# Two-layer transformer block on 8 cores: attention units ordered by token half, and the experts of the first half placed between the attention bursts of the second

## The chip, the cores and the metric

The kernel runs on the 8 cores of one Trainium2 chip. Each core computes one of 8 batch elements by itself; the cores exchange nothing. The metric is the device time of the slowest core, in microseconds (us).

## The reference, cut to what matters

Each core has 1024 tokens of width 256. Layer 0 (linear attention, a gelu network, and a narrow per-channel network) is not touched by the change. Layer 1 is softmax attention with 16 heads of width 16, followed by 8 experts that every token passes through, weighted by a small routing function of the token.

```python
q = x @ Wq + bq; latent = x @ Wl + bl; k = latent @ Wk + bk; v = latent @ Wv + bv
attn = softmax(einsum('bihd,bjhd->bhij', q, k) * SCALE)
out = einsum('bhij,bjhd->bihd', attn, v).reshape(B, S, D) @ Wo + bo
...
inh = sigmoid(x @ Wr / temperature)          # x: normalised residual, 8 experts
w = exp(-abs(inh - c) / 0.1) * in_zone        # fallback: top 2 of exp(-dist / 0.3)
...
gate = einsum('btd,edi->beti', x, Wg); up = einsum('btd,edi->beti', x, Wu)
out = weighted sum over experts of (silu(gate) * up) @ Wd
```

## The kernel before, in words

The program is written out by hand: each engine has its own instruction list, and semaphores join them. All products are made in float16 pairs (a high and a low part), three matmuls for each product.

**Attention.** The scores are made twice. A *row tile* has 128 query rows against 512 keys; VectorE reduces it to the row maxima (`row_max`). A *column tile* has 128 keys against 512 queries with the maximum already subtracted through extra rows of the operands; ScalarE takes its exponential. There are 8 *units* (`UNITS`), each of 4 heads (`g`, a group) and 512 queries (`ib`, the token half). A unit has 32 row tiles and 8 *bursts*; a burst is 4 column tiles (TensorE line L1291), 4 row tiles (L1229) and the 4 products with the values of the burst before (`values(n - 1)`, L1303, which carry the sums of the exponentials too). There are 64 bursts and 256 row tiles. The row tiles run ahead of the bursts by `AHEAD` = 38 tiles, so the last of them lie in burst 52. Bursts 53 to 63 have no row tiles.

**Banks.** PSUM has 8 banks. Row tiles go round banks 0, 1, 4, 5; column tiles round 2, 3, 7, and from burst 53 on round 2, 3, 7, 4, 5; the output of a unit gathers in bank 6. TensorE waits for the reader of a bank (VectorE for rows, ScalarE for columns) before it writes it again.

**Order of the units.** `g, ib = divmod(u, IB)`: the two token halves of a head group come one after the other. So neither half of the tokens has all its heads before unit 6 is done.

**After a unit,** ScalarE copies its output, VectorE transposes it in blocks and inverts the sums (`invert_sums`), GpSimd scales and splits it (`scale_outputs`), VectorE transposes it back (`turn_back`).

**Between attention and experts.** `out_attention` is the output projection (L1313), 16 matmuls of 256 columns for each pair of token tiles, two pairs in bursts 58 and 59, two after the bursts. `residual3` adds it to the stream and takes the statistics (L1712, L1427), `norm_aggr` and `norm_apply` normalise (L1434, L1446; GpSimd takes the power between them), TensorE transposes (L1069), ScalarE copies the high part (L846), VectorE makes the low part (`xT_los`, L1466).

**Experts.** `gate_up(j)` is 12 matmuls of 512 columns: the gate and the up product for one block of 128 hidden units of one expert and 512 tokens (32 of them). ScalarE takes silu, VectorE multiplies (`hidden`, L1721), ScalarE rounds to the high part (`hmoe_hi`), GpSimd makes the low part (L819). `down(e)` is 48 matmuls of 256 columns, and VectorE adds each result with its weight (`weigh`, L1817). The experts begin after burst 63. The routing is 28 small steps of VectorE (L1760 to L1806) with three exponentials of ScalarE, for all tokens at once, among the first gate products.

```python
for hh in range(GH):
    column_tile(n, hh)
    if row < UNITS * MAX_TILES:
        row_tile(row)
```

Of the kernel before, what the change touches and what calls it, by code (L numbers as in the profile page):

```python
# [61 lines left out]
ROW_BANK, COL_BANK, OUT_BANK = (0, 1, 4, 5), (2, 3, 7), 6  # L62
# [3 lines left out]
AHEAD = MAX_TILES + 6  # L66
CATCH_UP = 2

WD_AT = (2, 5) + tuple(BURSTS * e + 4 for e in range(1, EXPERTS - 1))

BLOCK = 32
INVERT_AFTER, SPREAD_AFTER = 2 * MAX_TILES + 20, 6
# [4 lines left out]
LATE_BURST, LATE_COL_BANK = 53, (4, 5)  # L77
EARLY_OUT = (58, 59)
ROUTER_BURST = 62

GATE_ORDER = [(e, i, m) for i in range(IB) for e in range(2) for m in range(ET)]
GATE_ORDER += [(e, i, m) for e in range(2, EXPERTS) for i in range(IB) for m in range(ET)]
HIDDEN_OF = [1 + max(j for j, (of, _, _) in enumerate(GATE_ORDER) if of == e) for e in range(EXPERTS)]

# [5 lines left out]
T_BANK = (4, 0, 0, 4, 0)  # L90
# [28 lines left out]
def build(nc, a, out):  # L119
# [3 lines left out]
    with ctx:  # L123
# [75 lines left out]
        def view(region, start, size, pattern, **kw):  # L199
# [11 lines left out]
                for k in range(2)]  # L211
# [22 lines left out]
        h_moe = [r2[:, 2048 * k:2048 * (k + 1)].bitcast(F16).rearrange("p (s m n) -> p s m n", s=2, m=ET)  # L234
                 for k in range(2)]
# [3 lines left out]
        oT = view(r3, 0, GROUPS * TOKENS, "p (g n) -> p g n", g=GROUPS)  # L239

        def o_parts(g, ib):

            return oT[:, g, ib * NB:ib * NB + NB // 2].bitcast(F16)

        moe_acc = view(r3, 0, TT * D, "p (t d) -> p t d", d=D)
        silu = view(r1, 0, 4 * NB, "p (s n) -> p s n", n=NB)
        pairs = [view(r3, 3072 + 512 * k, 512, "p (t e f) -> p t e f", e=EXPERTS, f=EXPERTS)
# [207 lines left out]

        def h_lo_is_done(n):
# [12 lines left out]
        def row_bank_of(n):  # L469
            return ROW_BANK[n % len(ROW_BANK)]  # L470
# [12 lines left out]
        def load_maxima(eng, u):  # L483

            g, ib = divmod(u, IB)
# [20 lines left out]
        for n in range(UNITS * MAX_TILES):  # L506
            row_before[n], last_in[row_bank_of(n)] = last_in.get(row_bank_of(n)), n

        col_turns = []
        for n in range(UNITS * BURSTS):
# [4 lines left out]
        first_late_turn = col_turns.index((exp_done, LATE_BURST * GH + 1))  # L517
        bank_of, turn_before, last_in = {}, {}, {}
        for k, turn in enumerate(col_turns):
            ring = COL_BANK if k < first_late_turn else COL_BANK + LATE_COL_BANK  # L520
            b = bank_of[turn] = ring[(k if k < first_late_turn else k - first_late_turn) % len(ring)]
            turn_before[turn], last_in[b] = last_in.get(b), turn
# [4 lines left out]
        def wait_for_col_bank(pe, turn):  # L527
# [3 lines left out]
            elif bank_of[turn] in LATE_COL_BANK:  # L531
                pe.wait_ge(rows_max_done, UNITS * MAX_TILES)
# [25 lines left out]
        def _(sp):  # L558
# [44 lines left out]
            sp.wait_ge(q1_lo_done, 3)  # L603
            load_group(sp, 0, "q", q_loaded[0], second_half)
# [4 lines left out]
            for g in (2, 3):  # L609
                load_group(sp, g, "q")  # L610
                load_group(sp, g, "k")

            for u in range(1, UNITS):
                sp.wait_ge(mT_done, u + 1)
                load_maxima(sp, u)
                if u + 1 < EXPERTS:
                    sp.wait_ge(split_d[u - 1].done, split_d[u - 1].done_at)
                    load_split(split_d[u + 1])

            for tp in range(4):  # L620
                sp.wait_ge(moe_done, (EXPERTS - 1) * TT + 2 * tp + 2)
# [6 lines left out]
        def _(pool):  # L628
# [177 lines left out]
            for u in range(UNITS):  # L806
                if u < UNITS - 2:
                    scale_outputs(pool, u)
                if u + 2 < EXPERTS:
                    lo_parts(split_d[u + 2])  # L810
            for s in range(2):
                rstds(NORM_ROUTER, s, 0)

            for e in range(EXPERTS):
                for j in range(4 * e, 4 * e + 4):
                    of, i, m = GATE_ORDER[j]
                    at = slice(i * NB, (i + 1) * NB)
# [6 lines left out]
        def _(act):  # L824
# [14 lines left out]
            def xT_his(n, i):  # L839

                at = slice(i * NB, (i + 1) * NB)
                for c in range(KC):
                    k = KC * i + c
                    if n not in gtmp:
                        act.wait_ge(xT_full, 4 * n + k + 1)
                        act.activation(xT[0][:, c, at], bank[T_BANK[n] + k][:], ACT.Copy).then_inc(xT_hi_done, 1)  # L846
                    elif c:

                        act.wait_ge(xT_full, 4 * n + k + 1)
                        for to in (xT[0][:, c, at], gtmp[n][:, k, :]):  # L850
                            act.activation(to, bank[T_BANK[n] + k][:], ACT.Identity, bias=beta[:, c:c + 1],
# [118 lines left out]
            def out_of_unit(u):  # L970
                g, ib = divmod(u, IB)
                act.wait_ge(av_done, BURSTS * (u + 1))

                if u in (0, GROUPS * IB // 2):
# [3 lines left out]
                act.activation(oT[:, g, ib * NB:(ib + 1) * NB], bank[OUT_BANK][:], ACT.Copy)\  # L978
# [7 lines left out]
            for n in range(UNITS * BURSTS):  # L986
                u, r = divmod(n, BURSTS)
                if n in WD_AT:
                    hi_part(split_d[WD_AT.index(n)])
                if r == BURSTS - 2 and u + 1 < UNITS:  # L990
                    maxima_to_rows(u + 1)
                for hh in range(GH):
                    tile = n * GH + hh
                    act.wait_ge(cols_full, tile + 1)
                    if n >= 2 and hh == 0:
                        act.wait_ge(av_done, n - 1)
                    act.activation(probs[:, tile % P_SLOTS, :], col_bank((exp_done, tile + 1))[:], ACT.Exp,  # L997
                                   scale=SCALE).then_inc(exp_done, 1)
                if r == 0 and u:
                    out_of_unit(u - 1)  # L1000
                if n == ROUTER_BURST:
                    xT_his(T_ROUTER, 0)
            out_of_unit(UNITS - 1)


            def silu_of(j):
                act.wait_ge(gate_full, j + 1)
                if j >= 4:
# [882 lines left out]
```

## Time and profile before

| | us |
|---|---|
| median of 3 runs | 500.81 (500.4 to 505.63) |
| the profiled execution, its own time | 500.33 |
| its span on the slowest core (core 1) | 498.6 (all cores 496.3 to 498.6) |
| PE / VectorE / ScalarE / GpSimd busy | 431.7 / 346.1 / 264.9 / 153.3 |
| granted TensorE clock, mean of the cores | 0.916 to 0.926 |

The busy times are sums over stages with different limits, so they do not by themselves say what a step costs. All times in the trace count from the start of the span. The first column tile starts at 185.98 us, the last products with values end near 358.77 us, and the experts run from there to the end.

### The profile page before, as it was taken

What the parts mean: (1) busy time and instruction counts of PE and PEld (TensorE: products, weight loads), DVE (VectorE), ACT (ScalarE), POOL (GpSimd) and SP (SyncE); (2) the same over time, 40 slices, a digit from 0 to 9 for tenths busy, and PEclk for the clock granted to TensorE, in tenths of its full rate; (3) what the DMA queues carried; (4) which work ended last, traced back from release to release, by engine and by line L of the source; (5) the groups of instructions that cost most, each with busy time, mean ns of one, the idle gap of its engine ahead of it and who ended that gap; (6) DMA issues with size and microseconds to landing.
All of it is one profiled execution on the core that took longest, in us unless ns stands there. A gap on an engine that the chain in (4) does not pass through costs nothing.

```text
span 498.6 us, 6924 instructions; the slowest of 8 cores (496.3 to 498.6 us)
## 1 busy us (share of the span) xinstructions
PE 431.7 (87%) x2588; PEld 199.8 (40%) x2588; DVE 346.1 (69%) x678; ACT 264.9 (53%) x470; POOL 153.3 (31%) x153
## 2 busy tenths in 40 slices
PE   1699699786587879988889888899898999999997
PEld 1348548365343211222222222223254655566656
DVE  5743748537885989999999999963474873444435
ACT  2664272744543215888887888897824323222240
POOL 3997538960413000020201102020032233222330
PEclk9989889978567755999999999999998999999999
DMA  7991000001001241000000000000000000000002
GB/s 217 303 244 46 0 2 1 0 1 42 1 7 33 76 103 38 23 2 22 1 24 2 23 22 1 24 2 2 1 0 1 1 0 1 0 3 1 0 1 84
DMA packets 16595, 16.92 MB, mean 34 GB/s; under 512 B 2865, under 2 KB 15026, under 8 KB 16562
## 3 DMA queue, kind: packets, MB, share of 16 engines
q1 hardware_dynamic: 16538, 16.47, 12.0%
q8 instruction: 20, 0.33, 0.3%
q14 instruction: 13, 0.11, 0.1%
q10 hardware_dynamic: 24, 0.02, 0.0%
HBM read 12.16 MB, written 1.05 MB: 26 GB/s over the span
## 4 chain that ended last, share of the span: by engine, by line
PE 45%; DVE 37%; ACT 6%; POOL 6%; issue 3%; DMA 1%; SPq 0%; ACTq 0%; DVEq 0%; POOLq 0%
PE bank L1055 29%; DVE row_max L1649 23%; PE bank L1229 4%; ACT r L997 3%; DVE r L1446 3%; PE bank L1303 2%; PE bank L1069 2%; PE bank L1291 2%; DVE r L1567 2%; POOL rstd L723 1%; PE bank L1313 1%; DVE xT L1466 1%; DVE bn L1427 1%; POOL k_stack L763 1%; POOL x_tok L758 1%
## 5 line engine op out<-in xcount | busy, mean ns | idle before, releaser
L1649 DVE TENSOR_REDUCE row_max<-bank 128x1 f32<-128x512 f32 x256 | 154.7, 678 | 5.3 <-PE bank L1229 5.3
L997 ACT ACTIVATE r<-bank 128x512 f32<-128x512 f32 x256 | 131.4, 607 | 25.3 <-PE bank L1291 25.2
L1229 PE MATMUL bank<-k_stack,q_stack 64*128 64x512 f16 x256 | 93.0, 426 | 7.8 <-DVE row_max L1649 3.8
L1291 PE MATMUL bank<-q_stack,k_stack 64*128 64x512 f16 x256 | 77.0, 393 | 13.5 <-ACT r L997 6.4
L1303 PE MATMUL bank<-r 128*32 128x512 f32 x512 | 69.6, 616 | 2.3 <-ACT r L997 1.3
L819 POOL TENSOR_TENSOR r<-r 128x512 f16<-128x512 f32 x32 | 37.5, 1175 | 78.7 <-ACT r L1017 78.7
L1010 ACT ACTIVATE r<-bank 128x512 f32<-128x512 f32 x32 | 19.0, 597 | 77.1 <-PE bank L1055 77.1
L1721 DVE TENSOR_TENSOR r<-r,bank 128x512 f32<-128x512 f32 x32 | 21.8, 685 | 46.2 <-PE bank L1055 45.0
L1291 PEld LDWEIGHTS bank<-q_stack,k_stack 64*128 64x128 f16 x256 | 18.2, 94 | 86.4 <-ACT r L997 67.6
L1055 PE MATMUL bank<-xT,wg_hi 128*128 128x512 f16 x128 | 44.2, 387 | 1.4 <-DVE xT L1466 1.1
L1055 PE MATMUL bank<-xT,wu_hi 128*128 128x512 f16 x128 | 43.5, 381 | 0.0
L1055 PE MATMUL bank<-wd_hi,r 128*128 128x256 f16 x256 | 42.3, 273 | 0.0
L1069 PE MATMUL bank<-ident,r 128*128 128x128 f32 x72 | 14.8, 374 | 29.3 <-DVE r L1446 29.3
L1229 PEld LDWEIGHTS bank<-k_stack,q_stack 64*128 64x128 f16 x256 | 20.5, 95 | 42.7 <-DVE row_max L1649 31.8
L1055 PE MATMUL bank<-wd_lo,r 128*128 128x256 f16 x128 | 34.9, 273 | 0.0
L1817 DVE SCALAR_TENSOR_TENSOR r<-bank,route,r 128x256 f32<-128x256 f32 x56 | 24.5, 479 | 12.9 <-PE bank L1055 12.9
L547 POOL TENSOR_TENSOR r<-r,sums_inv 128x256 f32<-128x256 f32 x6 | 3.7, 618 | 87.5 <-DVE sums_inv L1683 87.5
L1055 PEld LDWEIGHTS bank<-wd_hi,r 128*128 128x128 f16 x256 | 25.0, 98 | 4.4
L1069 PEld LDWEIGHTS bank<-ident,r 128*128 128x128 f32 x72 | 11.9, 194 | 33.3 <-DVE r L1446 18.8
L1055 PE MATMUL bank<-xT,wg_lo 128*128 128x512 f16 x64 | 24.8, 387 | 0.0
L720 POOL TENSOR_TENSOR var_eps<-mv,eps 128x4 f32<-128x4 f32 x8 | 1.6, 199 | 74.5 <-DVE mv L1434 74.5
L1055 PE MATMUL bank<-xT,wu_lo 128*128 128x512 f16 x64 | 24.3, 380 | 0.0
(224 smaller groups left out, 711.8 us busy)
## 6 DMA issues: line engine op xcount, KB each, us to landing
k_stack<-in_L_ffn_Wg_dram SPq DMA_DIRECT2D x1, 2048.0 KB, 10.6
q_stack<-in_L_ffn_Wu_dram SPq DMA_DIRECT2D x1, 2048.0 KB, 18.9
q_stack<-r SPq DMA_DIRECT2D x18, 64.0 KB, 2.3
k_stack<-r SPq DMA_DIRECT2D x18, 64.0 KB, 2.3
x_tok<-in_L_attn_x_dram SPq DMA_DIRECT2D x4, 256.0 KB, 3.9
wd_hi<-in_L_attn_w_dram SPq DMA_DIRECT2D x1, 1024.0 KB, 10.1
wd_lo<-in_L_attn_w_dram SPq DMA_DIRECT2D x1, 1024.0 KB, 13.4
r<-in_L_ffn_Wd_dram SPq DMA_DIRECT2D x4, 256.0 KB, 2.8
```

The lines of the kernel that those rows point to most:

```text
L819: pool.tensor_tensor(h_moe[1][:, of % 2, m, at], silu[:, j % 4, :], h_moe[0][:, of % 2, m, at], ALU.subtract).then_inc(hmoe_lo_done, 1)
L997: act.activation(probs[:, tile % P_SLOTS, :], col_bank((exp_done, tile + 1))[:], ACT.Exp, scale=SCALE).then_inc(exp_done, 1)
L1010: act.activation(silu[:, j % 4, :], bank[4 + 2 * (j % 2)][:], ACT.Silu).then_inc(silu_done, 1)
L1055: last = pe.matmul(out_ap, stationary[0](ps, c), moving(pm, c), start=(k == 0), stop=(k == len(terms) - 1))
L1069: last = pe.transpose(bank[T_BANK[n] + KC * i + c][:, t * P:(t + 1) * P], (n_tok[:, HT * i + t] if normed is None else normed[:, t]) [:, c ...
L1229: pe.matmul(bank[row_bank_of(n)][:], qs[rows, g, hh % PH, it * P:(it + 1) * P], ks[rows, g, hh % PH, jb * NB:(jb + 1) * NB], start=True, s ...
L1291: pe.matmul(col_bank((exp_done, tile + 1))[:], ks[rows, g, hh % PH, jt * P:(jt + 1) * P], qs[rows, g, hh % PH, ib * NB:(ib + 1) * NB], sta ...
L1303: last = pe.matmul(bank[OUT_BANK][32 * hh:32 * hh + 32, :], v_aug[:, jt, GH * g + hh, :], probs[:, (n * GH + hh) % P_SLOTS, :], start=(jt ...
L1446: dve.tensor_scalar(to, src[:, t, :], mv[:, t, 0:1], rstd[:, t:t + 1], ALU.subtract, ALU.mult).then_inc(norm_done, 1)
L1649: dve.tensor_reduce(row_max[:, u % 2, it, hh, jb:jb + 1], bank[row_bank_of(n)][:], AX_X, ALU.max)\
L1721: dve.tensor_tensor(silu[:, j % 4, :], silu[:, j % 4, :], bank[5 + 2 * (j % 2)][:], ALU.mult).then_inc(hmoe_done, 1)
L1817: dve.scalar_tensor_tensor(out=moe_acc[:, t, :], in0=bank[t // 2][:, (t % 2) * D:(t % 2 + 1) * D], scalar=route_w[:, t, e:e + 1], in1=(moe ...
```

## The change

- Units are ordered by half: `ib, g = divmod(u, GROUPS)`. Units 0 to 3 are the four head groups of token half 0, units 4 to 7 those of half 1. The stacks of group g are needed from unit g on, the second half of group 0's queries only at unit 4.
- After unit 3 the output projection of half 0 is made in bursts 36 and 38 (`OUT_AT`), the transposes in bursts 41 and 42, the routing product in burst 45, and the routing steps of half 0 in bursts 45 to 50. They use bank 5 (`SPARE_BANK`); from row tile 176 on (burst 32) the row tiles go round 0, 1, 4 only.
- The 32 `gate_up` products are ordered by half, and `down` is per half (16 of them, 24 matmuls each). The first 12 products stand in three slices of 4, before bursts 44, 51 and 58; slices 1 and 2 also have two `down` each. In a slice TensorE makes `gate_up(4k)`, then `values(n - 1)`, then the `down`s, then the other three products; then it goes on with the bursts. The remaining 20 products and 12 `down`s come after burst 63.
- Column tiles stay on banks 2, 3, 7 to the end (the late ring of five is gone).
- The routing is done per half, 28 steps for each. The projection, norm and transposes of half 1 come after burst 63, with the slices' successors between them.
- Rows ahead are 42 instead of 38 and only burst 0 catches up with 8 row tiles; burst 2 and later have the same row tiles as before. Column tiles take heads of the array half that the next row tile does not use; without row tiles the heads alternate.
- The low part of all experts' `wd` is made in units 0 to 3. `h_moe` lies in the query stacks, `silu` in another region. `scale_outputs` of unit 6 goes from VectorE to GpSimd.

```diff
-ROW_BANK, COL_BANK, OUT_BANK = (0, 1, 4, 5), (2, 3, 7), 6
+COL_BANK, OUT_BANK = (2, 3, 7), 6
+ROW_BANK, LATE_ROW_BANK, SPARE_BANK = (0, 1, 4, 5), (0, 1, 4), 5
-AHEAD = MAX_TILES + 6
-CATCH_UP = 2
+AHEAD = MAX_TILES + 10
+CATCH_UP = 1
-LATE_BURST, LATE_COL_BANK = 53, (4, 5)
-EARLY_OUT = (58, 59)
-ROUTER_BURST = 62
+FIRST_LATE_ROW = 176
+OUT_AT = (36, 38)
+TURN_AT = (41, 42)
+ROUTE_AT = 45
+ROUTE_EXP_AT = (46, 48)
+ROUTE_REST_AT = (47, 49, 50)
+SLICE_BURST = {0: 44, 1: 51, 2: 58, LAST_SLICE: ALL_BURSTS}
+SLICE = 4
+GATE_ORDER = [(e, i, m) for i in range(IB) for e in range(EXPERTS) for m in range(ET)]
+GATE_BANKS = ((0, 1), (5, 4))
...
# TensorE, in the loop over bursts
+                if n in MOE_BEFORE:
+                    k = MOE_BEFORE[n]
...
+                    gate_up(SLICE * k)
+                    values(n - 1)
...
+                    if k:
+                        down(2 * k - 2)
+                        down(2 * k - 1)
+                    for j in range(SLICE * k + 1, SLICE * (k + 1)):
+                        gate_up(j)
+                    pe.wait_ge(hmoe_done, SLICE * k + 3)
+                    if k:
+                        pe.wait_ge(moe_done, HT * 2 * k)
...
# VectorE, in the loop over bursts
+                if n in MOE_BEFORE:
+                    k = MOE_BEFORE[n]
+                    hidden(SLICE * k)
+                    if k:
+                        weigh(2 * k - 2)
+                        weigh(2 * k - 1)
+                    for j in range(SLICE * k + 1, SLICE * (k + 1)):
+                        hidden(j)
+                rows_maxima(ROWS_IN[n])
+                if r == 1 and u:
+                    invert_sums(u - 1)
+                if r == 2 and u:
+                    turn_back(u - 1)
+                if n in OUT_AT:
+                    residual3(OUT_AT.index(n))
...
+                if n == OUT_AT[1] + 1:
+                    norm_apply(NORM_ROUTER, 0, x_tok, n_router, first=0)
+                if n in TURN_AT:
+                    xT_los(T_ROUTER, 0, [TURN_AT.index(n)])
+                if n == ROUTE_AT:
+                    route_scores(0)
```

VectorE before, from the last row maxima on (L1649 are the row maxima, L1667 to L1672 a unit's maxima, L1680 and L1691 the transposes of `invert_sums` and `turn_back`, L1712 and L1427 `residual3`, L1446 `norm_apply`, L1466 `xT_los`):

```order
L1649 TENSOR_REDUCE row_max<-bank 128x1 x5
L1667 TENSOR_REDUCE head_max<-row_max 128x16
L1669 TENSOR_SCALAR m<-head_max 128x16
L1672 SCALAR_TENSOR_TENSOR m<-head_max,m 128x16
L1680 STREAM_TRANSPOSE r<-r 128x512
L1683 RECIPROCAL sums_inv<-r 128x16
L547 TENSOR_TENSOR r<-r,sums_inv 128x16x16
L550 CAST r<-r 128x16x16
L552 TENSOR_TENSOR r<-r 128x16x16
L1691 STREAM_TRANSPOSE r<-r 128x512
L1712 TENSOR_TENSOR x_tok<-bank,x_tok 128x512
```

VectorE now, bursts 36 to 42 (L1769 are the row maxima, L1825 and L1547 `residual3`, L1566 `norm_apply`, L1586 `xT_los`):

```order
L1769 TENSOR_REDUCE row_max<-bank 128x1 x2
L1825 TENSOR_TENSOR x_tok<-bank,x_tok 128x512
L1547 BN_STATS bn<-x_tok 128x6 x2
L1769 TENSOR_REDUCE row_max<-bank 128x1 x8
L1825 TENSOR_TENSOR x_tok<-bank,x_tok 128x512
L1547 BN_STATS bn<-x_tok 128x6 x2
L1542 MEMSET wait_cell 128x1
L1554 BN_AGGR mv<-bn 128x2 x4
L1769 TENSOR_REDUCE row_max<-bank 128x1 x4
L1566 TENSOR_SCALAR xT<-x_tok,mv,rstd 128x256 x4
L1769 TENSOR_REDUCE row_max<-bank 128x1 x8
```

The residual and the norm of half 0 stood behind the last row maximum and now stand between row maxima.

TensorE before, from the last two bursts to the first gate product (L1291 column tiles, L1303 values, L1069 transposes, L1055 experts; the number of the bank is shown):

```order
L1291 MATMUL bank3<-q_stack,k_stack 128x512
L1291 MATMUL bank7<-q_stack,k_stack 128x512
L1291 MATMUL bank4<-q_stack,k_stack 128x512
L1291 MATMUL bank5<-q_stack,k_stack 128x512
L1303 MATMUL bank6<-r0,r1 32x512 x8
L1055 MATMUL bank4<-xT,wg_hi 128x512
```

TensorE now, from the end of burst 43 into slice 0 (L1369 column tiles, L1306 row tiles, L1381 values, L1132 experts):

```order
L1369 MATMUL bank3<-q_stack,k_stack 128x512
L1306 MATMUL bank0<-k_stack,q_stack 128x512
L1381 MATMUL bank6<-r0,r1 32x512 x4
L1132 MATMUL bank0<-xT,wg_hi 128x512
L1132 MATMUL bank0<-xT,wg_lo 128x512
L1132 MATMUL bank0<-xT,wg_hi 128x512 x2
L1132 MATMUL bank0<-xT,wg_lo 128x512
L1132 MATMUL bank0<-xT,wg_hi 128x512
L1132 MATMUL bank1<-xT,wu_hi 128x512
```

The first gate product of the slice goes to bank 0, the bank of the row tile issued just before it; before, it stood behind the last values of the attention.

## Rows read from the trace of the kernel before

**Rows 1.** page, the span in 40 equal slices, busy share in tenths

```profile
DVE  5743748537885989999999999963474873444435
```

**Rows 2.** windows, busy time of PE, PEld, DVE, ACT, POOL, then granted clock

```profile
220.00:240.00 20.00, 17.69 (x125) 4.22 (x124) 19.86 (x37) 16.88 (x34) 1.77 (x2) 1.00 0.05 15
...
340.00:350.00 10.00, 9.74 (x78) 4.14 (x79) 5.71 (x12) 7.10 (x16) 0.00 (x0) 1.00 0.01 2
370.00:380.00 10.00, 6.62 (x28) 2.96 (x27) 6.45 (x8) 2.27 (x5) 4.51 (x5) 0.84 0.00 0
440.00:460.00 20.00, 20.00 (x132) 12.66 (x130) 8.93 (x19) 4.46 (x9) 4.62 (x4) 1.00 0.01 2
```

**Rows 3.** chain that ended last, one attention unit (start us, us, what)

```profile
225.70 12.64 DVE row_max L1649 x21
238.34 0.63 DVE r L1680
...
246.92 12.64 DVE row_max L1649 x21
```

**Rows 4.** timeline of one burst with row tiles (start us, us, engine, instruction)

```profile
273.54 0.39 PE L1291 MATMUL bank<-q_stack,k_stack 64*128 64x512 f16 x1
...
273.96 2.07 ACT L997 ACTIVATE r<-bank 128x512 f32<-128x512 f32 x4 [0.37 <-PE bank L1291]
...
274.61 0.39 PE L1291 MATMUL bank<-q_stack,k_stack 64*128 64x512 f16 x1 [0.25 <-ACT r L997]
...
274.93 1.07 PE L1303 MATMUL bank<-r 128*32 128x512 f32 x8
...
275.93 0.39 PE L1291 MATMUL bank<-q_stack,k_stack 64*128 64x512 f16 x1
```

**Rows 5.** timeline of PE, bursts without row tiles, near the end of attention

```profile
343.14 0.27 PE L1313 MATMUL bank<-wo_hi,r 128*128 128x256 f16 x1
...
344.98 0.61 PE L1291 MATMUL bank<-q_stack,k_stack 64*128 64x512 f16 x4
...
349.91 0.90 PE L1291 MATMUL bank<-q_stack,k_stack 64*128 64x512 f16 x4
...
351.91 0.86 PE L1291 MATMUL bank<-q_stack,k_stack 64*128 64x512 f16 x4
```

**Rows 6.** timeline of VectorE, steps for token half 0

```profile
345.16 0.69 DVE L1712 TENSOR_TENSOR x_tok<-bank,x_tok 128x512 f32<-128x512 f32 x1 [2.12 <-PE bank L1313]
...
349.20 0.75 DVE L1427 BATCH_NORM_STATS2 bn<-x_tok 128x6 f32<-128x256 f32 x2
...
351.78 1.38 DVE L1446 TENSOR_SCALAR xT<-x_tok,mv,rstd 128x256 f32<-128x256 f32 x4 [1.41 <-POOL rstd L723]
355.30 1.29 DVE L1466 TENSOR_TENSOR xT<-bank,xT 128x512 f16<-128x512 f32 x2 [2.14 <-ACT xT L846]
```

**Rows 7.** timeline of VectorE, routing

```profile
341.08 0.42 DVE L547 TENSOR_TENSOR r<-r,sums_inv 128x256 f32<-128x256 f32 x1
...
397.26 0.20 DVE L1795 RECIPROCAL route_sums<-route_sums 128x8 f32<-128x8 f32 x1
397.50 0.22 DVE L1796 TENSOR_TENSOR route<-route,route_sums 128x64 f32<-128x64 f32 x1
```

**Rows 8.** timeline of PE, experts and the second half's normalised rows

```profile
358.77 0.39 PE L1055 MATMUL bank<-xT,wg_hi 128*128 128x512 f16 x1
...
361.37 0.38 PE L1055 MATMUL bank<-xT,wg_hi 128*128 128x512 f16 x1
...
375.12 1.09 PE L1069 MATMUL bank<-ident,r 128*128 128x128 f32 x8 [2.32 <-DVE r L1446]
377.28 0.58 PE L1055 MATMUL bank<-xT,wg_hi 128*128 128x512 f16 x1 [1.07 <-DVE xT L1466]
...
380.48 0.59 PE L1055 MATMUL bank<-xT,wu_hi 128*128 128x512 f16 x2
```

**Rows 9.** timeline of ScalarE, a table load among the experts

```profile
388.90 1.28 ACT L1010 ACT_TABLE_LOAD   x1
```

More of the change, by code:

```diff
@@ L505, in build, with last_row_in, heads_of, slot_of @@
         row_before, last_in = {}, {}
-        for n in range(UNITS * MAX_TILES):
+        for n in range(ALL_ROW_TILES):
             row_before[n], last_in[row_bank_of(n)] = last_in.get(row_bank_of(n)), n
+        def last_row_in(b, before_burst):
+            end = ROWS_IN[before_burst].start if before_burst < ALL_BURSTS else ALL_ROW_TILES
+            return max(n for n in range(end) if row_bank_of(n) == b)
+        def heads_of(n):
+            upper = [row_of(row)[1] // PH for row in ROWS_IN[n][0:GH]]
+            if not upper:
+                return (0, 2, 1, 3)
+            heads = {0: [0, 1], 1: [2, 3]}
+            order = [heads[1 - half].pop(0) for half in upper]
+            return tuple(order + heads[0] + heads[1])
+        def slot_of(n, hh):
+            return (n * GH + heads_of(n).index(hh)) % P_SLOTS
         col_turns = []
-        for n in range(UNITS * BURSTS):
+        for n in range(ALL_BURSTS):
             if n == 0 or n % BURSTS == BURSTS - 2 and n // BURSTS + 1 < UNITS:
@@ L1035, in _ @@
[L1035 to L1040 removed]
+            hmoe_hi(len(GATE_ORDER) - 1)
         @block.tensor
@@ L1418, in _ @@
+            down(2 * EXPERTS - 1)
         @block.vector
@@ L1721, in hidden @@
                 dve.tensor_tensor(silu[:, j % 4, :], silu[:, j % 4, :],
[L1722 to L1742 removed]
+                                  bank[GATE_BANKS[j % 2][1]][:], ALU.mult).then_inc(hmoe_done, 1)
             steps = 0
@@ new lines, in _ @@
+            hidden(12)
+            invert_sums(UNITS - 1)
+            turn_back(UNITS - 1)
+            weigh(4)
+            hidden(13)
+            residual3(2)
+            residual3(3)
+            norm_aggr(NORM_ROUTER, 1)
+            norm_apply(NORM_ROUTER, 1, x_tok, n_tok)
+            weigh(5)
+            hidden(14)
+            xT_los(T_ROUTER, 1)
+            hidden(15)
+            weigh(6)
+            hidden(16)
+            hidden(17)
+            route_scores(1)
+            route_zone(1)
@@ L1832 @@
+            weigh(7)
+            hidden(18)
+            route_ranks(1)
+            hidden(19)
+            route_weights(1)
+            weigh(EXPERTS)
+            for e in range(2, EXPERTS):
+                for m in range(ET):
+                    hidden(HALF_GATES + ET * e + m)
+                weigh(EXPERTS + e - 1)
+            weigh(2 * EXPERTS - 1)
 ROUTE_Z = 1
```

574 lines of the change are left out of this document (317 added, 257 removed).

## Prediction

> **What bounds the kernel now.** I read the page's strip of busy shares first: VectorE is at nine tenths or more through the middle of the attention and far lower after it [rows 1]. The windows say the same in numbers: from 220 to 240 us VectorE is busy 19.86 of 20 us and TensorE 17.69, while from 440 to 460 us TensorE is busy 20.00 and VectorE 8.93 [rows 2]. So there are two long stages with different limits, and a step costs or is free by the stage in which it stands. The chain confirms the first limit: it runs for a whole unit through row maxima and the two transposes of VectorE, 21.22 us from 225.70 to 246.92, 0.602 us for a row maximum (12.64 / 21) [rows 3]. This *row stretch* lasts until the 256th row tile, about 331 us.
>
> Behind VectorE a second loop is nearly as slow. In one burst the first column tile is issued at 273.54, its exponential begins 0.42 later, the fourth column tile needs the bank of the first and goes at 274.61, the values at 274.93, and the next burst at 275.93: 2.39 us [rows 4]. Four row maxima are 2.41. Bursts 53 to 63 have no row tiles and five column banks, and one takes 2.00 us (349.91 to 351.91) [rows 5]. From 358.77 on the matmuls run back to back: a `gate_up` takes 2.60 us (358.77 to 361.37) [rows 8]. The holes of that stage are few: 2.3 us before the transposes of half 1, 1.1 behind them, and then eight matmul starts spread over 3.20 us (377.28 to 380.48) where eight at full speed take 1.73, so 1.5 lost at the lower of the two clock levels, right after the holes [rows 8]. The clock of that window is 0.84 [rows 2].
>
> **The change part by part.** All against the profiled execution, 500.33 us; the median is 0.5 above it.
>
> *The work that only moves.* Twelve gate products (31.2 us) and four half `down`s leave the TensorE-bound stage and stand in the attention. A slice cannot overlap row maxima, because TensorE runs its list in order and VectorE finds no new row tile. So this part is neutral: the same matmuls, the same clock. The gain or loss is at the edges.
>
> *A. VectorE's steps for half 0, +10.2.* They were free and now stand between row maxima. Two `residual3` at 0.72 + 0.75 are 2.9, aggregation 0.45, `norm_apply` 1.4, `xT_los` 1.3 [rows 6]: 6.1. Routing of half 0: 23 short steps, at 0.24 from start to start [rows 7], and five on 128x256 that I take at 0.42 plus 0.03, the cost of another VectorE step of that size [rows 7]. Of these the scores (0.3), the zone (1.5) and the ranks (3.0) stand among row maxima, 4.8. The 13 weight steps (3.0) and a `turn_back` of 0.65 fall at the end of burst 50, right before slice 1, where TensorE is busy with its first gate product: they are hidden, and the `turn_back` no longer costs what it did: 6.1 + 4.8 - 0.65. The bounds are 8 (short steps at half size are cheaper) and 12.
>
> *B. VectorE waits for TensorE, +4.8.* In bursts 36 and 38 `residual3` waits for a projection that stands behind the values. From the last row tile's issue: 0.32, values 1.0, projection 1.85 (343.14 to 344.98) [rows 5] and about 0.3 to the reader, 3.5; VectorE has work for at most 1.8 (three row banks of 0.6). So 1.7 to 1.9 each, 3.8. In bursts 41, 42 and 45 the chain transposes, ScalarE copy, low part is partly covered by the block transposes that stand ahead: 1.0 for the three. Behind each of these waits are the next four row maxima, and TensorE behind their banks. Bounds 2 and 7.
>
> *C. Edges of the slices, +4.7.* Into slice 0: the gate product wants bank 0, which the last row tile has just filled, so TensorE waits until VectorE is dry, and `values(43)`, which was hidden, is now counted (1.0). Out of it: 0.2 matmul, 0.4 latency, and `hidden(3)` (0.7) before the first row maximum, less the 0.6 that would have passed anyway: 1.9 in all. Slice 1 starts one row tile earlier (last row in bank 1): 1.3. Slice 2 lies among bursts without rows: ScalarE ends its silu and high part with the matmuls and loads the exponential table, 1.28 [rows 9], so its first exponential starts 0.8 later than in a plain burst, and the column ring has to fill: 1.5. At the exits of slices 0 and 1 the table load hides behind three row tiles that VectorE has in hand. Bounds 2 and 8.
>
> The Trainium skill, "ScalarE: Activation LUTs", section "What ACT_TABLE_LOAD costs", puts a switch of tables at 2.66 us, the load and a drain of about 1.38. The row shows 1.28 for the load and the next silu 1.3 us behind its start, with no drain, so the trace disagrees and the sum goes by the row. By the page the three exits would be 1.4 us later each.
>
> *D. Bursts 53 to 63, -1.1.* Gone from here: two projections (3.6) and eight transposes (1.1). Against that the ring of three column banks returns: 0.42 + 0.65 + 0.25 + 1.0 = 2.32 a burst by [rows 4] instead of 2.00, over ten bursts +3.2, and 0.4 for the maxima's copy that a ring of three does not hide. Bounds -3 (the alternating heads bring the loop down to the exponentials' 2.07) and +1.
>
> *E. Three row banks, +0.5.* A row tile now waits for the maximum three before it. By [rows 4] first row, maximum, fourth row, values, next row come to 0.42 + 0.60 + 0.1 + 0.32 + 1.0 = 2.44 against 2.41, over some 17 bursts. Bounds 0 and +3.
>
> *F. After burst 63, -6.6.* The 1.3 us that TensorE waited for the last exponentials now hold `gate_up(12)`. The holes of the half-1 norm and the slow clock behind them, 2.3 + 1.1 + 1.5, now have two `down`s, `gate_up(13)` and `(14)` in front of the transposes and `gate_up(15)`, `down(6)` behind: I find no wait that is longer than its cover. The routing product of half 0 (0.6) has left, and I keep 0.5 for a hole that I overlooked. Bounds -7.5 and -3.
>
> The start: four more row tiles ahead fill VectorE's wait for the first maxima, but the maxima are due two row tiles later; from burst 2 on the rows per burst are the same. I put it at nothing, with -1 to +1.
>
> Sum: 10.2 + 4.8 + 4.7 - 1.1 + 0.5 - 6.6 = +12.5, so 500.3 + 12.5 = 512.8 us.
>
> **The rivals.**
>
> *Faster: VectorE's steps cost nothing.* If TensorE's loop of 2.39 us, not VectorE's 2.41, sets the pace, the moved steps would fit in pauses and A and B vanish: 512.8 - 15.0 = 497.8, and with the slices' edges at their lower bound 495. Against it: VectorE is busy 19.86 of 20 [rows 2], and a unit takes 21.22, 2 us more than eight loops of TensorE [rows 3, 4]. It decides for faster from the point where VectorE has over 14 us of free time in bursts 36 to 52; the row of the window shows 0.1 us in 20. Chance 0.08.
>
> *Smaller edges.* B and C at half, D at its lower bound: 512.8 - 2.4 - 2.4 - 1.9 = 506. The waits overlap more than I think. For it: each was added up singly. Chance 0.2.
>
> *Slower: the ring of three row banks couples.* Each time VectorE does another step, TensorE stops at the next row tile, its values come later, and VectorE then waits for the row tile behind them; if that costs one row maximum (0.6) in each of 20 bursts, +12: 525. Against it the loop of 2.44 worked out in E. With half of it, 519. Chance 0.12.
>
> *The drain of the tables is real at the slices.* Exponentials first start 2.7 us behind the high part at each exit, and then neither the three row tiles in hand nor anything in slice 2 covers it: 512.8 + 4.1 = 516.9. The row at 388.90 speaks against it, but there ScalarE switched to silu, not to the exponential. Chance 0.05. (The rule is that of the Trainium skill's page named under C.)
>
> **How the numbers follow.** The forecast band, 508 to 518, has 0.55; smaller edges 0.2 (502 to 508); the free VectorE 0.08 (494 to 502); the coupled ring 0.12 (517 to 526); the drain 0.05. The range 503 to 522 leaves out the free VectorE, the upper half of the coupled ring and the lowest of the small edges. About 1% (5 us) is what a measurement of this kernel can tell from no change. Below 495.5: 0.05, a part of the first rival. Within 1%: 0.12. Slower: 0.83.
>
> **What the changed profile would show.** A: in bursts 36 to 50 the chain stays on VectorE, and two units there take some 8 and 7 us more than 21.2, slices not counted. B: `residual3` waits about 1.8 us for TensorE. C: 1 to 2 us without row maxima beyond the matmuls of each slice. D: bursts without rows 2.3 us apart. F: no hole over 1 us in TensorE after burst 63, and the stage after the last values some 50 us shorter than 139.8, of which 44 are matmuls that moved. The prediction is wrong if VectorE shows pauses in bursts 45 to 50 that its moved steps fill, or if TensorE in a slice waits for silu or the hidden product. I have the fewest rows for the slices' edges: nothing in the trace of before switches between bursts and experts and back.

## The result and the profile after

| | median us | range | ratio to the kernel before (95%) |
|---|---|---|---|
| before | 500.81 | 500.4 to 505.63 | 1 |
| changed | 531.58 | 528.31 to 565.48 | 1.0577 [1.0519, 1.0635] |
| changed, run once more beside the experiments | 531.14 | 529.87 to 533.01 | 1.0554 [1.0511, 1.0597] |

The change made the kernel 28.9 us slower (0.0577 x 500.8); I had forecast 12.5. In some executions, of either kernel, cores of one die show a lower clock and the time is longer (hence upper ends such as 565.48); the ratios leave these out. Each ratio is to the kernel before, run beside it. Beside the experiments that took about 502.6 us, so one thousandth of a ratio is 0.5 us. The rows below are of the second measurement. The profile of the first tells the same: from 420 to 430 us four of its cores are at a clock of 0.50.

I read the page's strips first: TensorE, VectorE and the granted clock, in 40 slices of 13.25 us.

```profile
PE   1799699995689989888898779869899899999997
DVE  5744728557769989999999892994403106666443
PEclk9988778886567559999999999979859859999999
```

VectorE is full up to 310 us, as in [rows 1], then empty in the slices. New is the third strip: from 340 us on the clock digit falls to 7, 8, 5, 8, 5 in places where nothing was forecast to fall. The windows of the slowest core put that in numbers (columns: the stretch, its length, busy time of TensorE, weight load, VectorE, ScalarE and GpSimd, granted clock, DMA share, GB/s).

```profile
220.00:240.00 20.00, 17.19 (x124) 4.02 (x120) 19.86 (x38) 17.19 (x34) 2.87 (x4) 1.00 0.08 28
345.00:360.00 15.00, 10.33 (x51) 2.58 (x44) 13.10 (x34) 6.73 (x13) 2.02 (x3) 0.77 0.01 2
375.00:390.00 15.00, 13.34 (x53) 2.72 (x53) 4.52 (x10) 10.86 (x22) 1.75 (x2) 0.65 0.01 1
420.00:435.00 15.00, 13.95 (x56) 1.71 (x48) 0.00 (x0) 9.32 (x19) 0.20 (x1) 0.52 0.00 1
440.00:460.00 20.00, 20.00 (x152) 14.28 (x146) 14.71 (x37) 5.77 (x10) 4.74 (x6) 1.00 0.00 1
```

220 to 240 and 440 to 460 answer to [rows 2] and are as they were. Between them lie three stretches at a low clock on this core: bursts 47 to 50, the bursts behind slice 1, and the bursts behind slice 2. In the last the clock is 0.52, which is the lower level (1.2 GHz) nearly throughout, and TensorE is "busy" 13.95 of 15 us. Busy at half speed looks like busy at full speed; only the count of instructions and the clock column tell them apart. The other seven cores fall behind slice 0 too (0.62 to 0.83 from 330 to 340 us).

TensorE behind slice 2 shows how it gets there (start, length, line, kind; in brackets the idle time ahead of it and who ended it).

```profile
414.85 0.38 PE L1132 MATMUL bank<-xT,wu_hi 128*128 128x512 f16 x1
415.16 0.60 PE L1369 MATMUL bank<-q_stack,k_stack 64*128 64x512 f16 x3
417.05 1.86 PE L1369 MATMUL bank<-q_stack,k_stack 64*128 64x512 f16 x4 [1.28 <-ACT r L1088]
419.51 0.39 PE L1369 MATMUL bank<-q_stack,k_stack 64*128 64x512 f16 x1 [0.61 <-ACT r L1088]
419.83 1.30 PE L1381 MATMUL bank<-r 128*32 128x512 f32 x8
422.89 1.93 PE L1381 MATMUL bank<-r 128*32 128x512 f32 x8
426.58 1.93 PE L1381 MATMUL bank<-r 128*32 128x512 f32 x8
430.28 1.93 PE L1381 MATMUL bank<-r 128*32 128x512 f32 x8
433.97 1.93 PE L1381 MATMUL bank<-r 128*32 128x512 f32 x8
```

Up to 415 us TensorE ran gate products at full clock. Then the column banks are filled, and it waits for the exponentials: from 415.16 to 419.83 it has eight short column tiles and no values, since the change made `values(n - 1)` inside the slice. From then on the values take 1.93 us instead of 1.00 to 1.07, and the bursts stand 3.69 apart (422.89, 426.58, 430.28, 433.97). The next gate product ends it: its first matmuls still take over 0.6 us, the values at 439.38 take 1.06.

The Trainium skill, "TensorE: Matmul & The Clock Gate", section "HAM oscillation — how this bites in real kernels", tells of a kernel in which each wait for data lets the work behind it start at half clock. The trace agrees: the fall follows the thin stretch, and the matmuls behind it run at half speed. The waits in it are short, 1.28 and 0.61 us.

Behind slice 1 the same thing happens (values of 1.93 at 382.39, 386.49, 390.18 and 393.88). The fall between bursts 47 and 50 has another beginning. These are VectorE's rank steps of half 0, with the steps around them.

```profile
349.90 0.42 DVE L1885 TENSOR_SCALAR route_sums<-route_sums 128x4 f32<-128x4 f32 x1
350.36 0.43 DVE L1891 TENSOR_TENSOR r<-route 128x256 f32<-128x256 f32 x1
350.82 0.50 DVE L1892 TENSOR_TENSOR r<-route 128x256 f32<-128x256 f32 x1
351.36 0.77 DVE L1893 TENSOR_TENSOR r<-r,before 128x256 f32<-128x256 f32 x1
352.16 0.43 DVE L1895 TENSOR_TENSOR r<-r 128x256 f32<-128x256 f32 x1
353.07 2.48 DVE L1769 TENSOR_REDUCE row_max<-bank 128x1 f32<-128x512 f32 x4
```

And TensorE beside them: 3.78 us without a matmul, because its next instruction is a row tile whose bank VectorE has not read, and then values at 1.93.

```profile
353.82 0.60 PE L1306 MATMUL bank<-k_stack,q_stack 64*128 64x512 f16 x1 [3.78 <-DVE row_max L1769]
354.36 1.93 PE L1381 MATMUL bank<-r 128*32 128x512 f32 x8
```

The first gate product of slice 1 then takes 4.1 us (356.22 to 360.31) instead of 2.6.

The cores differ, and in this execution the core that lost least at the clock is the quickest.

```profile
core 3: 523.4 us, clock 0.879
core 5: 530.0 us, clock 0.864
core 7: 520.4 us, clock 0.891
```

Core 7 kept a clock of 1.00 from 375 to 405 us, where core 5 had 0.65 and 0.78. Behind slice 2 core 7 fell too, with the same tiles and the same waits, but its clock came back after two slow bursts:

```profile
417.88 1.93 PE L1381 MATMUL bank<-r 128*32 128x512 f32 x8
421.36 1.07 PE L1381 MATMUL bank<-r 128*32 128x512 f32 x8
```

So it was on cores 2, 3 and 7. On the other five the clock stayed low until the next gate product. The metric takes the slowest.

The counted steps of the forecast came nearly as priced. VectorE's waits for the projection (B, forecast 1.8 each) are 0.96 and 1.56, the one for ScalarE's high part is 0.28, and the one for the routing product in burst 45 is 0.48.

```profile
291.42 0.69 DVE L1825 TENSOR_TENSOR x_tok<-bank,x_tok 128x512 f32<-128x512 f32 x1 [0.96 <-PE bank L1391]
299.56 0.69 DVE L1825 TENSOR_TENSOR x_tok<-bank,x_tok 128x512 f32<-128x512 f32 x1 [1.56 <-PE bank L1391]
314.99 0.69 DVE L1586 TENSOR_TENSOR xT<-bank,xT 128x512 f16<-128x512 f32 x1 [0.28 <-ACT xT L906]
```

The last values start at 439.38 and end at 440.4, and the span ends at 530.0: 89.6 us, 50.2 less than 139.8, as step F has it. TensorE is busy 20.00 of 20 us from 440 to 460.

### The profile page after: what moved, and what is told of

Its sections match the earlier page's. It is cut to its first block, busy times and chain, and to the rows that moved or that the text cites. A ratio compares the mean times of both kernels' runs of the same rounds, so it can differ in the third digit from the quotient of the medians.

```text
span 526.6 us, 6991 instructions; the slowest of 8 cores (516.5 to 526.6 us)
## 1 busy us (share of the span) xinstructions
PE 444.4 (84%) x2588; PEld 200.3 (38%) x2588; DVE 346.5 (66%) x703; ACT 274.4 (52%) x479; POOL 154.4 (29%) x156
## 4 chain that ended last, share of the span: by engine, by line
PE 45%; DVE 32%; ACT 6%; POOL 5%; DMA 4%; issue 4%; SPq 3%; POOLq 0%; ACTq 0%; DVEq 0%
PE bank L1132 27%; DVE row_max L1769 21%; PE bank L1381 7%; DMA q_stack<-in_L_ffn_Wu_dram 4%; PE bank L1369 4%; SPq L612 3%; ACT r L1088 2%; PE bank L1306 2%; DVE r L1566 2%; DVE r L1687 2%; PE bank L1146 1%; PE bank L1391 1%; DVE bn L1547 1%; POOL k_stack L815 1%; POOL rstd L775 1%
## 5 line engine op out<-in xcount | busy, mean ns | idle before, releaser
L1769 DVE TENSOR_REDUCE row_max<-bank 128x1 f32<-128x512 f32 x256 | 155.8, 684 | 6.9 <-PE bank L1306 6.7
L1306 PE MATMUL bank<-k_stack,q_stack 64*128 64x512 f16 x256 | 92.7, 431 | 16.9 <-DVE row_max L1769 12.6
L1369 PE MATMUL bank<-q_stack,k_stack 64*128 64x512 f16 x256 | 84.7, 419 | 21.2 <-ACT r L1088 16.9
L1381 PE MATMUL bank<-r 128*32 128x512 f32 x512 | 76.3, 671 | 0.0
L867 POOL TENSOR_TENSOR q_stack<-r,q_stack 128x512 f16<-128x512 f32 x32 | 37.2, 1164 | 131.7 <-ACT q_stack L1057 131.7
L1834 DVE TENSOR_TENSOR r<-r,bank 128x512 f32<-128x512 f32 x32 | 21.9, 687 | 72.1 <-PE bank L1132 71.4
L1369 PEld LDWEIGHTS bank<-q_stack,k_stack 64*128 64x128 f16 x256 | 19.1, 96 | 102.3 <-ACT r L1088 78.6
L1132 PE MATMUL bank<-xT,wg_hi 128*128 128x512 f16 x128 | 45.0, 393 | 0.6 <-DVE row_max L1769 0.6
L1132 PE MATMUL bank<-xT,wu_hi 128*128 128x512 f16 x128 | 43.4, 380 | 0.0
L1132 PE MATMUL bank<-wd_hi,q_stack 128*128 128x256 f16 x256 | 42.7, 273 | 0.1
L1306 PEld LDWEIGHTS bank<-k_stack,q_stack 64*128 64x128 f16 x256 | 20.5, 96 | 50.3 <-DVE row_max L1769 37.0
L1146 PE MATMUL bank<-ident,r 128*128 128x128 f32 x72 | 13.9, 357 | 28.2 <-DVE r L1566 28.2
L1132 PE MATMUL bank<-wd_lo,q_stack 128*128 128x256 f16 x128 | 34.9, 273 | 0.0
L1928 DVE SCALAR_TENSOR_TENSOR r<-bank,route,r 128x256 f32<-128x256 f32 x56 | 24.2, 479 | 10.5 <-PE bank L1132 10.4
L1132 PEld LDWEIGHTS bank<-wd_hi,q_stack 128*128 128x128 f16 x256 | 24.7, 98 | 7.7 <-issue 2.5
L1057 ACT ACTIVATE q_stack<-r 128x512 f16<-128x512 f32 x32 | 20.0, 626 | 11.4 <-DVE r L1834 9.2
L1132 PE MATMUL bank<-xT,wg_lo 128*128 128x512 f16 x64 | 25.1, 392 | 0.0
L1132 PE MATMUL bank<-xT,wu_lo 128*128 128x512 f16 x64 | 24.3, 379 | 0.0
```

What stands on the lines that cost most here:

```text
L1057: act.activation(h_moe[0][:, e % 2, m, i * NB:(i + 1) * NB], silu[:, j % 4, :], ACT.Copy)\
L1132: last = pe.matmul(out_ap, stationary[0](ps, c), moving(pm, c), start=(k == 0), stop=(k == len(terms) - 1))
L1146: last = pe.transpose(turn_bank(n, KC * i + c)[:, t * P:(t + 1) * P], (n_tok[:, HT * i + t] if normed is None else normed[:, t]) [:, c * P ...
L1306: pe.matmul(bank[row_bank_of(n)][:], qs[rows, g, hh % PH, it * P:(it + 1) * P], ks[rows, g, hh % PH, jb * NB:(jb + 1) * NB], start=True, s ...
L1369: pe.matmul(col_bank((exp_done, tile + 1))[:], ks[rows, g, hh % PH, jt * P:(jt + 1) * P], qs[rows, g, hh % PH, ib * NB:(ib + 1) * NB], sta ...
L1381: last = pe.matmul(bank[OUT_BANK][32 * hh:32 * hh + 32, :], v_aug[:, jt, GH * g + hh, :], probs[:, slot_of(n, hh), :], start=(jt == 0), st ...
```

## The experiments

Two theories stood at the start. *Clock*: the excess over the forecast is the clock, and it falls where TensorE has little to do between two dense stretches. *Steps*: the excess lies in the forecast's own terms (waits of VectorE, edges of the slices), and the low clock is only what waiting looks like.

**Silu without its table.** The experts' silu becomes an exponential, so the values of the experts are not silu's; in exchange no table is loaded at the slices.

```diff
-act.activation(silu[:, j % 4, :], bank[...][:], ACT.Silu)
+act.activation(silu[:, j % 4, :], bank[...][:], ACT.Exp)
```

> The changed kernel with the exponential in place of silu in all 32 expert products (so the experts' values are not silu's): ScalarE never switches tables around the slices. Theory K (clock): what the forecast missed, about 15 us, is TensorE at the lower clock level after the slices, because it is thinly loaded there. If the 1.28 us table load at each exit is what thins it, the median falls from 531 to 516 to 519 and the windows behind the slices show a clock of 1.00. If the missing products with the values are enough by themselves, it falls only by the loads' own 1 to 3 us, to 528 to 530, with the clock still down. Rival E (edges at full clock cost more than the 4.7 us I had): 526 to 529 and no clock change.

Measured: 528.72 us (527.87 to 531.09), 1.0533 [1.0456, 1.061], 2.4 us by the medians and not separable from the changed kernel. The clock of 400 to 440 us is still 0.79 on four of the cores. So the table load is not what thins TensorE out behind slice 2: on core 0 it waits 0.47 and 0.61 us there without the load, and the clock falls all the same. Behind slice 1 it may have a part. Without it all eight cores have a clock of 1.00 from 375 to 405 us, while in the changed kernel five cores were at 0.50 to 0.66 from 380 to 390 us. That is one execution of each, and the time of the slowest core hardly moved, so it stays open.

**Values at their usual place.** In the slice TensorE only waits for the exponentials of the burst before, and makes their values behind the next burst's tiles.

```diff
 gate_up(SLICE * k)
-values(n - 1)
+pe.wait_ge(exp_done, n * GH)
...
-if n and n not in MOE_BEFORE:
+if n:
     values(n - 1)
```

> The changed kernel, but the products with the values of the burst before a slice stay at their usual place behind the tiles of the burst after the slice, instead of standing inside the slice. Theory K: TensorE has values to multiply 2 us after each slice instead of 5, so the clock falls less: 515 to 522, plus about 1 us saved in each slice because the values are hidden again. Rival E: only the 3 us of the values, 527 to 529, same clock.

Measured: 518.12 us (517.36 to 556.83), 1.0302 [1.0278, 1.0325]: 12.7 us less than the changed kernel (0.0252 x 502.6). The same place of TensorE's list in its profile:

```profile
408.20 0.60 PE L1369 MATMUL bank<-q_stack,k_stack 64*128 64x512 f16 x3
410.09 0.39 PE L1369 MATMUL bank<-q_stack,k_stack 64*128 64x512 f16 x1 [1.29 <-ACT r L1088]
410.40 1.06 PE L1381 MATMUL bank<-r 128*32 128x512 f32 x8
412.87 1.07 PE L1381 MATMUL bank<-r 128*32 128x512 f32 x8
415.26 1.06 PE L1381 MATMUL bank<-r 128*32 128x512 f32 x8
417.65 1.06 PE L1381 MATMUL bank<-r 128*32 128x512 f32 x8
```

The wait of 1.29 us for the exponentials is the same, but the first values come 2.1 us behind the gate product instead of 4.6, and the bursts stand 2.39 apart. The clock is 1.00 on all cores from 360 to 440 us. This edit has two effects at once, though: it keeps the clock and it hides up to 1.0 us of values in each slice.

**More work, to keep the clock.** The changed kernel, with ten matmuls of 512 columns that nothing uses, five each behind the third and the fourth column tile of the burst behind a slice.

```diff
+if n in MOE_BEFORE and turn >= 2:
+    pe.wait_ge(silu_done, SLICE * (MOE_BEFORE[n] + 1))
+    for _ in range(5):
+        pe.matmul(bank[SPARE_BANK][:], wg[0][:, 0, 0, 0:P], xT[0][:, 0, 0:NB], start=True, stop=True)
```

> The changed kernel with nothing moved, plus 10 idle-time matmuls of 512 columns (2.2 us of work at full speed, results never read) in the burst behind each slice, five before the fourth column tile and five behind it, while TensorE waits for the exponentials. It is more work and moves nothing else, so it tests the clock by itself. Theory K: the clock behind the slices stays up and the ratio falls from 1.058 to 1.03 to 1.04. Rival (e2 won because its values were hidden again and the column loop ran on): the same time as the changed kernel or up to 3 us more, 1.058 to 1.064.

Measured: 523.98 us (523.31 to 556.64), 1.0404 [1.0379, 1.0429]. TensorE has 30 matmuls more and the kernel is 7.5 us faster than the changed one (0.0150 x 502.6; the intervals are apart). Behind slice 2:

```profile
412.59 0.60 PE L1369 MATMUL bank<-q_stack,k_stack 64*128 64x512 f16 x3
413.13 1.25 PE L1487 MATMUL bank<-xT,wg_hi 128*128 128x512 f16 x5
414.48 0.39 PE L1369 MATMUL bank<-q_stack,k_stack 64*128 64x512 f16 x1
414.80 1.25 PE L1487 MATMUL bank<-xT,wg_hi 128*128 128x512 f16 x5
417.37 1.07 PE L1381 MATMUL bank<-r 128*32 128x512 f32 x8
419.76 1.06 PE L1381 MATMUL bank<-r 128*32 128x512 f32 x8
```

The values keep 1.07, and from 375 to 440 us the clock is 1.00 on all eight cores. What remains is the fall at the ranks (0.66 to 0.83 from 350 to 360 us). No wait, step or table was removed here, so this run alone refutes *steps* for at least 7.5 us and shows the clock as the cause of them.

**No slices.** All twelve products stand behind burst 63; the order by halves and VectorE's early steps stay.

```diff
-SLICE_BURST = {0: 44, 1: 51, 2: 58, LAST_SLICE: ALL_BURSTS}
+SLICE_BURST = {0: ALL_BURSTS}
```

> The changed kernel with all three slices moved behind burst 63 (order by halves, projection, norm and routing of half 0 stay between the row maxima). Theory K: the slices' edges (4.7 us by my sum) and all clock loss behind them go: 510 to 514, cores within 3 us of each other. Rival E gives the same time but at a clock that was already high in the windows behind the slices. Rival A/B (VectorE's moved steps and its waits cost more than 15 us): 518 to 525.

Measured: 517.42 us (516.85 to 520.8), 1.0307 [1.0251, 1.0363]: equal to the run with the values late, within some 3 us, and above the expected 510 to 514. The expectation left out two things. The 13 weight steps and the `turn_back` that slice 1 hides (3.0 + 0.65) are open again here, and the fall at the ranks is still there (0.50 to 0.65 from 340 to 350 us, on all cores). So slices that keep the clock neither gain nor lose, and their edges cost about what slice 1 hides, 3.7 us. C had 4.7, but with 1.0 for lone values at slice 0 and again at slice 1; without these it is 2.7.

**No slices, only the routing late.** `ROUTE_AT` and its successors go from bursts 45 to 50 to bursts 58 to 63, where there are no row tiles.

```diff
-ROUTE_AT = 45
-ROUTE_EXP_AT = (46, 48)
-ROUTE_REST_AT = (47, 49, 50)
+ROUTE_AT = 58
+ROUTE_EXP_AT = (59, 61)
+ROUTE_REST_AT = (60, 62, 63)
```

> e3 with the routing of half 0 alone moved behind the last row maximum; projection, norm and transposes stay between the row maxima. Splits the 13.8 us between e3 and e4. Without a slice to hide the last weight steps, the routing is 7.8 us of steps and 0.4 of waiting in e3 by my prices, less 0.6 us of TensorE work that comes back: 7 to 8 us less than e3, ratio 1.014 to 1.017. If the waits for TensorE weigh more than the steps, most of it stays: 1.020 to 1.026. The windows also tell which of the two groups lowers the clock from 315 to 360 us.

Measured: 508.82 us (508.06 to 509.58), 1.0107 [1.0084, 1.013], 10.0 us less than without slices, where 7 to 8 were expected. The steps are 7.8 by the forecast's prices. The windows of core 0, first without slices, then with the routing late as well, show what the rest is:

```profile
330.00:345.00 15.00, 9.22 (x49) 1.79 (x48) 14.24 (x36) 7.35 (x17) 2.01 (x3) 0.83 0.00 1
```

```profile
330.00:345.00 15.00, 12.80 (x88) 3.28 (x87) 12.24 (x23) 12.11 (x24) 1.68 (x3) 1.00 0.01 2
```

With VectorE's steps between the rows TensorE has 49 matmuls in 15 us instead of 88, and the clock falls to 0.83. Two of the ten microseconds are the clock or the waits around it; the interval of either ratio is wide enough that I call this an estimate.

**No slices, all steps of half 0 late.** Projection in bursts 53 and 54, transposes in 56 and 57, routing as above.

```diff
-OUT_AT = (36, 38)
-TURN_AT = (41, 42)
+OUT_AT = (53, 54)
+TURN_AT = (56, 57)
```

> As e3, and projection, norm, transposes and routing of half 0 moved behind the last row maximum (bursts 53 to 63). By my sum A and B (15 us) go and 4.7 us of TensorE work come into the open again: 10 to 11 us less than e3, about 501. If the steps were nearly free between the row maxima (the rival of a free VectorE), it is at most 3 us less than e3 or even slower.

Measured: 504.21 us (503.13 to 544.92), 1.003 [1.0015, 1.0044]: 13.9 us less than without slices. The expectation forgot the 3.65 that slice 1 had hidden. By the forecast's terms it is A 10.2 + 3.65 + B 4.8, less 4.7 of TensorE's work (3.6 + 1.1, step D) that returns to bursts 53 to 63: 14.0. The match is partly luck: the routing part gives 10.0 where 7.8 was priced, and the projection part 3.9 (1.0107 to 1.003) where 6.2 was, since B's waits were shorter.

**Residual and ranks one place later.** The run with the values late, with `residual3` one burst behind its projection and the ranks in burst 50.

```diff
-ROUTE_REST_AT = (47, 49, 50)
+ROUTE_REST_AT = (47, 50, 50)
...
-if n in OUT_AT:
-    residual3(OUT_AT.index(n))
+if n - 1 in OUT_AT:
+    residual3(OUT_AT.index(n - 1))
```

> e2 with each residual step of VectorE one burst behind its projection (so that VectorE does not wait for it) and the rank steps of the routing moved from burst 49 to burst 50, in front of slice 1. By terms A and B: 2.5 to 3.8 us of waits go and 3.0 us of steps fall under the slice's matmuls, 5 to 7 us less than e2, ratio 1.016 to 1.020. If VectorE's waits were already covered by the row tiles in hand: 1.024 or more.

Measured: 515.02 us (514.81 to 515.76), 1.0234 [1.0208, 1.0259]: 3.4 us less than with the values late, where 5 to 7 were expected. Both waits of `residual3` are gone from the profile, but not their time. VectorE waits for the next row tile instead (core 0):

```profile
292.63 2.48 DVE L1769 TENSOR_REDUCE row_max<-bank 128x1 f32<-128x512 f32 x4 [1.25 <-PE bank L1306]
300.77 2.48 DVE L1769 TENSOR_REDUCE row_max<-bank 128x1 f32<-128x512 f32 x4 [1.89 <-PE bank L1306]
```

That is 3.1 us on every core, against 0.96 + 1.56 + 0.24 = 2.8 with the values late. So the time goes with the projection in TensorE's list, not with the place of `residual3`. The gain lies at the ranks: from the routing scores to the last product of slice 1 (L1862 to L1834) core 0 needs 32.4 us, with the values late 36.7. The rank steps, 3.5 us, now fall beneath the slice's matmuls, and the clock of 315 to 360 us is 1.00 on six cores (0.89 to 0.96 with the values late). How the two divide this run does not tell.

**A fourth column bank from burst 53 on.** On top of the run with all steps late.

```diff
+LATE_BURST, LATE_COL_BANK = 53, (4,)
...
+ring = COL_BANK if k < first_late_turn else COL_BANK + LATE_COL_BANK
```

> e4 with a ring of four column banks (2, 3, 7, 4) from burst 53 on instead of three. Term D of the forecast says that a burst without row tiles takes 2.3 to 2.4 us with three banks and 2.0 with five. If four are enough: 3 to 4 us less than e4, ratio 0.994 to 0.998, which would be the fastest version of the order by halves. If the values and the exponentials set that pace themselves: no change, 1.003.

Measured: 499.85 us (498.37 to 526.99), 0.9926 [0.9906, 0.9945], 5.2 us less than with three banks (3 to 4 were expected) and 0.7% faster than the kernel before. TensorE in the last bursts:

```profile
354.59 1.07 PE L1392 MATMUL bank<-r 128*32 128x512 f32 x8
356.66 1.06 PE L1392 MATMUL bank<-r 128*32 128x512 f32 x8
358.62 1.06 PE L1392 MATMUL bank<-r 128*32 128x512 f32 x8
360.79 1.07 PE L1392 MATMUL bank<-r 128*32 128x512 f32 x8
```

A burst takes 2.07 us ((360.79 - 354.59) / 3), against 2.39 with three banks and 2.00 with five [rows 5]. Where the projections and transposes stand among these bursts, the fourth bank gives ScalarE work through them too; I take that for the rest of the 5.2.

**The same with plain heads.** In bursts without rows the heads go 0, 1, 2, 3 instead of 0, 2, 1, 3.

```diff
-    return (0, 2, 1, 3)
+    return (0, 1, 2, 3)
```

> e6 with the column tiles of the bursts without row tiles in the plain order of heads (0, 1, 2, 3) instead of alternating between the halves of the array. If the alternation is part of why e6 beats the kernel before: 1 to 3 us slower than e6, ratio 0.994 to 0.999, with the four column tiles issued over 0.9 us instead of 0.5. If the gain of e6 over the kernel before is all from the work that now fills the holes behind the attention: unchanged, 0.9926.

Measured: 499.65 us (498.69 to 538.72), 0.9921 [0.9898, 0.9945]: no difference. The alternation does nothing there.

**The changed kernel once more.**

> The changed kernel as it is, on the chip of the experiments, so that the ratios of e1, e2 and e5 do not hang on another chip. Theory K: again 1.05 to 1.06, with cores that differ by 10 us or more in span and a clock below 0.9 in some windows between 320 and 440 us. If it is 1.04 here, the filler (e5) has shown nothing.

Measured: as in the table at the top; its profile is the one shown.

## Why the prediction missed

The direction was right and the size was not: 28.9 us against 12.5, outside the range.

- **The step that failed: "the same matmuls, the same clock".** The forecast priced the moved work at nothing beyond its edges, because TensorE runs its list in order. The matmuls are the same, but they no longer cost the same. Four numbers carry this: values of 1.93 us instead of 1.06, bursts 3.69 apart instead of 2.39, 7.5 us won back by work that nothing uses, and 12.7 by leaving the values where they were. On core 5 eight bursts at 3.69 make 8 x 1.30 = 10.4 us. [Rows 2] and [rows 8] had it in view: a window at 0.84 and eight matmul starts spread over 3.20 us right behind two holes. I used that row for a gain (F) and did not ask where the change makes new holes.
- **C's last edge, slice 2, was where it showed.** The forecast had 1.5 us: the first exponential late, and a ring to fill. The wait is there (1.28 and 0.61), and in itself as priced; the forecast stopped at the wait and did not ask what follows it. Without the clock the edges are about 3.7 us with the values hidden, give or take 3; the forecast's 4.7 is 2.7 without its lone values.
- **A held nearly**, +10.2: the steps have the priced lengths, but for the ranks (3.5 us, priced at 3.0), and stand where they were put. What was missing is what TensorE does meanwhile: 3.78 us without a matmul, and some 2 us more at the low clock.
- **B was too large.** 0.96 + 1.56 + 0.28 + 0.48 = 3.3 us in the waits I could name, forecast 4.8.
- **D was too favourable.** The ring of three takes 2.39 us a burst, not 2.32: that is 0.7 more over ten bursts. The starts in [rows 4], 273.54 and 275.93, are already 2.39 apart; I added up its parts instead and lost 0.07. The run with a fourth bank says that the ring of three costs 5.2 us where I had 3.2 + 0.4, though with the projections and transposes of half 0 among the late bursts.
- **F held**: 50.2 us shorter, forecast some 50, no hole over 1 us. With the 44 that moved that is a gain of 6.2. The forecast wrote 6.6, but its own terms (1.3 + 2.3 + 1.1 + 1.5 + 0.6, less 0.5) make 6.3.
- **E** was not tested apart. In bursts 36 to 50 of core 5 VectorE waits for row tiles 0.24 and 0.38 us, 0.6 together, forecast 0.5.

The sum, mended: 12.5 + 12.7 (values in the slices, clock and hidden values) + 2 (clock at the ranks) - 1.5 (B) + 1.6 (D) = 27.3. The lone values of slices 0 and 1 stand in C already, 2.0, so it is 25.3, of 28.9 or, by the second measurement, 27.8 (0.0554 x 502.6). The rest that is not accounted for is 2.5 to 3.6 us.

The runs give the same way without estimates, each step give or take 1 to 3 us: from the changed kernel the late values take off 12.7, moving the slices out adds 0.3, the late routing takes off 10.0, the other late steps 3.9 and the fourth bank 5.2. That leads from 27.8 above the kernel before to 3.7 below it.

**The rivals.** The free VectorE is refuted: VectorE is busy 19.86 of 20 us, as before, and taking all steps of half 0 out from between the row maxima saved 13.9 us. The coupled ring gave 525 and thus the nearest number, by a mechanism that is not there: it had VectorE wait 0.6 us for a row tile in each of 20 bursts. In bursts 36 to 50, with three row banks and the moved steps, it waits twice:

```profile
295.52 2.48 DVE L1769 TENSOR_REDUCE row_max<-bank 128x1 f32<-128x512 f32 x4 [0.24 <-PE bank L1306]
337.29 5.01 DVE L1769 TENSOR_REDUCE row_max<-bank 128x1 f32<-128x512 f32 x8 [0.38 <-PE bank L1306]
```

The drain of the tables is refuted at the place where I feared it. ScalarE behind slice 2:

```profile
414.46 0.62 ACT L1057 ACTIVATE q_stack<-r 128x512 f16<-128x512 f32 x1
415.10 1.28 ACT L1088 ACT_TABLE_LOAD   x1
416.39 2.07 ACT L1088 ACTIVATE r<-bank 128x512 f32<-128x512 f32 x4
```

The load starts with the end of the high part, and the exponential with the end of the load. The Trainium skill, "ScalarE: Activation LUTs", section "What ACT_TABLE_LOAD costs", adds a drain of about 1.38 us to each switch; this trace disagrees.

**What stays open.** How the 12.7 us divide between the clock and the hidden values: at least 7.5 are the clock. Whether the table load has a part in the fall behind slice 1. Why the cores of one execution fall at different places, and come back after two bursts or only in the next gate product, when all run the same program. And whether slices could gain where the bursts around them are dense.

## What to carry to other kernels

Before you call moved work neutral, look at the seam: where a dense stretch of matmuls gives way to a loop that first has to fill through another engine, count what TensorE has to do in between, for a low clock can outlast the hole that made it and multiply its price. Here it lasted two bursts on three cores and more than four on the others, while the busy share read over 90%; read the clock column and the instruction count. And a step of VectorE that sits between row maxima costs its own length, and the stillness of TensorE beside it can cost the clock as well. With all such steps behind the last row maximum the order by halves came to 1.003. But a wait belongs to the work that causes it: setting only the waiting step later moved the wait to the next one.

## What the runs showed of the hardware that was not expected

- A low clock outlasted its cause: on core 5, from 419.83 to 436 us, TensorE was busy all but some 0.26 us of each 3.69 us burst, at a clock of 0.52, and it came back only inside the next gate product. On cores 2, 3 and 7 the same bursts brought it back after two of them. It is not explained.
- In the run without slices, cores 4 and 5 alone had a clock of 0.86 from 240 to 280 us, in plain attention that ran at 1.00 on the other six with the same instructions; values took 1.26 us there, 1.07 elsewhere. It is not explained.
- Three, four and five column banks give bursts of 2.39, 2.07 and 2.00 us: the fourth is worth 0.32. The fifth's 0.07 is within the spread of single bursts with four (1.96 to 2.17).
